# A three-layer transformer-like block on 8 cores: second expert layer in plain float32, biases as fp32r rows, shorter routing

## The chip, the cores and the metric

The kernel runs on the 8 NeuronCores of one Trainium2 chip, with no exchange between them. The time is that of the slowest core, in device microseconds (us). The engines of a core are named as in the profile: PE (TensorE, matrix products), PEld (its weight loads), DVE (VectorE), ACT (ScalarE), POOL (GpSimd) and SP (SyncE, which here only starts transfers). Each takes its instructions strictly in the order in which they were written, and waits on counters (semaphores) for the others.

## The reference

The input x has 4 sequences of 1024 tokens with 256 features. Three layers follow one another:

```
x = x + 0.5 * ffn(layernorm(x))
x = x + attn(layernorm(x))
x = x + 0.5 * ffn(layernorm(x))

ffn(x):   4 experts; gate = x @ gate_W + gate_b; top 2, softmax over them
          h   = relu(layernorm(x @ W1[e] + b1[e]) * g1[e] + be1[e])
          out = layernorm(h @ W2[e] + b2[e]) * g2[e] + be2[e]
          result = sum of the two chosen experts by weight, + x
attn(x):  q, k, v, a, g = projections of a normed x
          y = associative scan over time with a complex decay made from a
          result = (q * real(y) * silu(g)) @ wo
```

All four experts are computed for every token, and the two that were not chosen get the weight 0.

## The kernel before

A core takes one half of a sequence (512 tokens). For the scan it also needs the state at its start, so it computes the first ffn and the scan for all 1024 tokens that lie before and in its half. Tokens go in blocks of 256: four blocks through the first ffn (runs 0 to 3), four through the scan, and the two own blocks through the second ffn (runs 4 and 5).

**Exact products.** An fp32r operand is a float32 rounded to a short mantissa. A float32 product is made of three fp32r ones: each operand is split into a high part (a rounded copy) and a low part (the rest), and PE adds high x high, high x low and low x high into one bank (`exact_product`, L243 to L248). So every operand costs two elementwise passes ahead of its use: for x `x_high` on ACT and `x_low` on DVE; for the hidden state h `relu` on ACT (L602), `h_high` on DVE (L487) and `h_low` on DVE or POOL (L491); for the weights `weights_high` on ACT and `weights_low` on DVE (L1002, L1008), which also subtract the row means (`weight_means`).

**One run of an ffn.** `stats_x`, `norm_x`, `x_transpose`, the split of x; `gate_scores` and the routing on DVE (`scores`, `compare`, `route`, `route_end`: 17 small instructions that mostly wait for the one before); four steps `layer1(r, n)` of 6 fp32r matmuls with 512 columns and one bias matmul (three bf16 rows, L338); row norms by `squares_a` (ACT), `norm01` (ACT) and `norm23` (DVE, L481); `h_transpose` of each expert; `relu` and the split of h; four steps `layer2(r, n)` of one bias matmul with 512 columns (L390) and 12 fp32r matmuls with 256 columns; `squares_z`, `scale_z` (DVE, L508), and the mix of the experts on POOL or DVE (L541). `weights_transpose` and `shift` (L356, two matmuls) add the chosen be2.

**The scan.** `z_transpose` and its split, seven projections per own block (ar, ai, k, v, g, q and at the end o, by `out_product`), 12 fp32r matmuls each; then elementwise work for magnitude and angle, prefix scans on DVE (L781, L803), `gate_y`, the split of y by `y_high` (DVE, L832) and `y_low` (POOL, L960), and `add_out`.

**What sets the order.** One list of calls for each engine, written out by hand at the end of the kernel (PE from L1160, ACT from L1306, DVE from L1499, POOL from L1106, SP from L1068). Work of different runs is interleaved in them. Where PE would stand idle, `keep_busy` issues bf16 matmuls on zeros (L266). SP loads x by blocks, W1, W2, g2, be2 and the seven scan weights, mostly as rows of 1 KB.

## Time and profile before

| What | before |
|---|---|
| times of three runs | 229.57, 229.67, 229.87 us; median 229.67 us |
| span of the profiled execution, slowest core | 229.3 us |
| spans of the eight cores | 223.3 to 229.3 us |
| PE busy | 183.0 us (80%), 1113 instructions |
| DVE busy | 191.9 us (84%), 424 instructions |
| ACT busy | 152.0 us (66%), 459 instructions |
| POOL busy | 91.5 us (40%), 104 instructions |

The profile shows one execution on its slowest core, from the first to the last instruction. That span is 229.3 us; the runs' own times lie 0.3 to 0.6 us above it, so the profiled execution stands for the median of 229.67 us. Busy is the time in which an engine has at least one instruction under way. PE's matmuls overlap (one of 256 columns lasts 0.28 us and the next can start 0.12 us after it), so that PE can be nearly all busy and still have room; what it can do is read from the distance between starts.

### The profile page before, as it was taken

The numbers are of one execution on the slowest core, as the hardware profiler recorded it, in microseconds if no ns is written. First come the engines' busy times: TensorE is split into PE (matmuls) and PEld (weight loads), VectorE is DVE, ScalarE is ACT, GpSimd is POOL, SyncE is SP. The second block draws the span as 40 slices with busy tenths as digits, with TensorE's granted clock in tenths as the row PEclk, the third lists the DMA queues.
The fourth block names the chain that finished last, engine by engine and source line by source line (L and its number), as shares of the span: only waits on it lengthen the run. The fifth ranks groups of instructions, "written<-read, shape, count | busy, mean of one in ns | idle before, by whom it ended". The sixth has DMA issues, their size and how long they took to land.

```text
span 229.3 us, 3541 instructions; the slowest of 8 cores (223.3 to 229.3 us)
## 1 busy us (share of the span) xinstructions
PE 183.0 (80%) x1113; PEld 145.3 (63%) x1113; DVE 191.9 (84%) x424; ACT 152.0 (66%) x459; POOL 91.5 (40%) x104
## 2 busy tenths in 40 slices
PE   5269679899899899898999564691296999999790
PEld 3256357577767577786888454691285867668580
DVE  3288749798998999999999988999999776856985
ACT  3362568876986798697967759467560246788742
POOL 6600000136587518169849640452405310000991
PEclk9958775999999999999999999798578899999978
DMA  5589400000000000000000000000000000000002
GB/s 149 132 222 324 144 1 3 0 0 0 3 0 3 3 0 0 1 3 0 1 3 0 1 3 0 0 0 0 0 3 0 0 1 0 4 0 0 3 23 69
DMA packets 6650, 6.30 MB, mean 27 GB/s; under 512 B 1066, under 2 KB 6504, under 8 KB 6632
## 3 DMA queue, kind: packets, MB, share of 16 engines
q1 hardware_dynamic: 6520, 6.06, 9.2%
q8 instruction: 9, 0.15, 0.3%
q14 instruction: 9, 0.07, 0.1%
q10 hardware_dynamic: 16, 0.01, 0.0%
q0 software_dynamic: 96, 0.01, 0.0%
HBM read 5.54 MB, written 0.52 MB: 26 GB/s over the span
## 4 chain that ended last, share of the span: by engine, by line
DVE 34%; PE 20%; issue 4%; ACT 3%; DVEq 1%; ACTq 0%
PE bank L246 6%; DVE x L541 5%; PE bank L247 4%; PE bank L248 4%; DVE kvb L803 4%; DVE phi L781 3%; DVE kvc L803 3%; DVE shared L508 2%; PE bank L373 2%; DVE sqa L776 2%; DVE phi L788 2%; DVE hT_hi L487 2%; DVE hT_lo L491 1%; DVE sqa L786 1%; ACT junk L573 1%
## 5 line engine op out<-in xcount | busy, mean ns | idle before, releaser
L573 ACT ACTIVATE junk<-bank 128x256 bf16<-128x256 f32 x96 | 35.9, 383 | 21.1 <-PE bank L338 13.0
L246 PE MATMUL bank<-w_hi,hT_hi 128*128 128x256 f32 x96 | 30.0, 313 | 0.0
L247 PE MATMUL bank<-w_lo,hT_hi 128*128 128x256 f32 x96 | 27.3, 285 | 0.0
L248 PE MATMUL bank<-w_hi,hT_lo 128*128 128x256 f32 x96 | 27.3, 285 | 0.0
L246 PE MATMUL bank<-w_hi,xT_hi 128*128 128x512 f32 x48 | 22.8, 475 | 3.5 <-ACT shared L590 3.5
L266 PE MATMUL bank<-zeros 128*128 128x256 bf16 x160 | 22.9, 307 | 2.4 <-POOL zeros L1120 2.4
L602 ACT ACTIVATE shared<-bank,cols 128x256 f32<-128x256 f32 x48 | 23.8, 566 | 1.2 <-PE bank L373 1.1
L246 PEld LDWEIGHTS bank<-w_hi,hT_hi 128*128 128x128 f32 x96 | 18.5, 193 | 6.1 <-issue 6.1
L626 POOL TENSOR_TENSOR shared<-shared,alpha 128x256 f32<-128x256 f32 x7 | 5.6, 801 | 40.0 <-DVE alpha L531 36.2
L266 PEld LDWEIGHTS bank<-zeros 128*128 128x128 bf16 x160 | 17.0, 110 | 6.1 <-POOL zeros L1120 2.4
L247 PE MATMUL bank<-w_lo,xT_hi 128*128 128x512 f32 x48 | 20.0, 417 | 0.0
L248 PE MATMUL bank<-w_hi,xT_lo 128*128 128x512 f32 x48 | 19.9, 415 | 0.0
L573 ACT ACTIVATION_READ_ACCUMULATOR junk<-bank 128x1 f32 x96 | 19.7, 205 | 0.0
L247 PEld LDWEIGHTS bank<-w_lo,hT_hi 128*128 128x128 f32 x96 | 18.6, 194 | 0.0
L248 PEld LDWEIGHTS bank<-w_hi,hT_lo 128*128 128x128 f32 x96 | 18.6, 194 | 0.0
L508 DVE TENSOR_TENSOR shared<-bank,g2b 128x512 f32<-128x512 f32 x24 | 16.1, 683 | 2.5 <-ACT junk L573 2.4
L541 DVE SCALAR_TENSOR_TENSOR x<-shared,alpha,x 128x256 f32<-128x256 f32 x20 | 14.9, 745 | 1.1
L1064 POOL TENSOR_TENSOR w_ar_lo<-sqa,w_ar_hi 128x512 fp32r<-128x512 f32 x1 | 1.6, 1603 | 35.4 <-ACT w_ar_hi L1060 35.4
L481 DVE TENSOR_SCALAR shared<-bank,r_a 128x256 f32<-128x256 f32 x24 | 10.5, 478 | 5.7 <-ACT r_a L550 5.6
L246 PEld LDWEIGHTS bank<-w_hi,xT_hi 128*128 128x128 f32 x48 | 9.8, 204 | 8.5 <-issue 5.3
L373 PE MATMUL bank<-ident,shared 128*128 128x128 f32 x96 | 14.4, 289 | 0.0
L487 DVE CAST hT_hi<-shared 128x512 fp32r<-128x512 f32 x24 | 12.3, 524 | 1.8 <-ACT shared L602 1.7
(223 smaller groups left out, 571.0 us busy)
## 6 DMA issues: line engine op xcount, KB each, us to landing
shared<-in_L_ffn_W SPq DMA_DIRECT2D x8, 256.0 KB, 4.9
x<-in_x SPq DMA_DIRECT2D x4, 256.0 KB, 7.0
g2b<-in_L_ffn_g SPq DMA_DIRECT2D x1, 512.0 KB, 7.0
out_x<-x SPq DMA_DIRECT2D x4, 128.0 KB, 1.7
sqa<-in_L_attn_wa SPq DMA_DIRECT2D x1, 256.0 KB, 6.2
sqb<-in_L_attn_wa SPq DMA_DIRECT2D x1, 256.0 KB, 6.5
mag<-in_L_attn_wk SPq DMA_DIRECT2D x1, 256.0 KB, 6.7
phi<-in_L_attn_wv SPq DMA_DIRECT2D x1, 256.0 KB, 6.5
```

Of the source, the lines that this page charges most:

```text
L246: pe.matmul(out, lh, rh, start=first, stop=False, skip_group_check=True)
L247: pe.matmul(out, lh, rl, start=False, stop=False, skip_group_check=True)
L248: return pe.matmul(out, ll, rh, start=False, stop=last, skip_group_check=True)
L266: pe.matmul(bank[:, 0:PT], zeros[:, 0:P], zeros[:], start=True, stop=True, skip_group_check=True)
L373: m = pe.transpose(bank[:, h * PT + j * P:h * PT + (j + 1) * P], hn[r % 2][:, j, e * D + h * P:e * D + (h + 1) * P], ident[:])
L481: dve.tensor_scalar(hn[r % 2][:, j, e * D:(e + 1) * D], L1B[1][:, (e - 2) * D:(e - 1) * D], r_a[:, e:e + 1], None, ALU.mult).then_inc(S["n ...
L487: dve.tensor_copy(hT[0][:, e, :], hT32[:, e, :]).then_inc(S["hhi"], 1)
L508: dve.tensor_tensor(u[r % 2][:, j, at], ZB[n % 2][:], g2b[:, at], ALU.mult).then_inc(S["zfree"], 1)
L541: m = dve.scalar_tensor_tensor(xs, u[r % 2][:, j, e * D:(e + 1) * D], alpha[r % 2][:, j, e:e + 1], xs, ALU.mult, ALU.add)
L573: act.activation(junk[:, to + e, :], bank[:, e * D:(e + 1) * D], ACT.Square, accum_out=sums[:, e:e + 1]).then_inc(signal, 1)
L602: act.activation(hT32[:, e, h * PT:(h + 1) * PT], TB[e % 2][:, h * PT:(h + 1) * PT], ACT.Relu, scale=cols[:, n:n + 1], bias=cols[:, 8 + n: ...
L803: dve.tensor_tensor_scan(v[s][:, at], mag[s][:, at], v[s][:, at], start, ALU.mult, ALU.add)\
```

## The change

- **Layer 2 in float32.** `relu` writes one of two float32 buffers `hT`, W2 stays float32 with its means subtracted in place, and a `layer2` step is 4 float32 matmuls of 256 columns (L417) in place of 12 fp32r ones. `h_high`, `h_low` and the split of W2 are gone. The same is done to `out_product` (so `y_high` and `y_low` are gone) and to `shift`.
- **Biases as fp32r rows.** Sixteen rows hold the high parts and the low parts of the eight bias rows, and `pick` holds ones in the two rows wanted. A step's bias is 2 fp32r matmuls of 256 columns (L331) in place of one bf16 matmul of 512. The three transfers of the bias parts and POOL's chain ahead of them are gone; DVE makes the rows (`split_biases`), POOL the picks (`bias_picks`).
- **First block on unsplit weights.** Run 0 multiplies the float32 x (`x_full`) by W1 with only the means subtracted, so layer 1 of run 0 waits for no split; W1 is split later for runs 1 to 5. The second token half of run 0 goes to two other banks (`l1_bank`). The centring is shared by ACT (rows 0 and 1 of each half) and POOL (rows 2 and 3).
- **Shorter routing.** 11 instructions in place of 17: one difference and one comparison with a tiny tie-break, no split of the weights, and no copy at the end.
- **Inputs laid out per partition.** The host packs x, W1, W2 and the scan weights so that a partition's part is one piece (2 to 12 KB), and the small inputs into two arrays, which ACT's queue loads. PE no longer transposes g1, be1 and gamma.
- Two `warm_setup` calls (16 zero matmuls) ahead of the first layer 1 are gone, and `gate_scores(pe, 0)` goes behind `layer1(pe, 0, 1)`.

Otherwise the lists keep their order. The core of the diff:

```diff
+        def l1_bank(r, j, eh):
+
+            return ZB[eh] if r == 0 and j == 1 else L1B[eh]
+
+        def wait_xT(eng, r):
+
+            if r == 0:
+                eng.wait_ge(S["xhi"], 1)
+            else:
+                eng.wait_ge(S["xlo"], r)
...
+        def bias(pe, bank, layer, eh, first, last):
+
+            for e in range(2):
+                m = pe.matmul(bank[:, e * D:(e + 1) * D], pick[:, layer, 2 * eh + e, :], b_rows[:],
+                              start=first and e == 0, stop=last and e == 1, skip_group_check=True)
+            return m
+
         def layer1(pe, r, n):
 
             j, eh = n // 2, n % 2
             if n == 0:
-                pe.wait_ge(S["xlo"], r + 1)
+                wait_xT(pe, r)
             if r == 0:
-                pe.wait_ge(w_ready[0][eh], 2 * KT)
+                pe.wait_ge(w1_centred[eh], 2 * KT)
+            if r == 1:
+                pe.wait_ge(w1_ready[eh], 1)
             if r == BLOCKS and n == 0:
                 pe.wait_ge(A["flip"], BLOCKS)
             if r == BLOCKS and n == 1:
                 pe.wait_ge(A["ai_sq"], BLOCKS)
-            after(pe, S[("norm01", "norm23")[eh]], r * 4 + 2 * j)
-            bank, at = L1B[eh], slice(eh * BANK, (eh + 1) * BANK)
+            if r > 0:
+                pe.wait_ge(S[("norm01", "norm23")[eh]], r * 4 + 2 * j - (2 if r == 1 and j == 0 else 0))
+            bank = l1_bank(r, j, eh)
             for k in range(KT):
                 tok = slice(k * PT + j * P, k * PT + (j + 1) * P)
-                exact_product(pe, bank[:], part(xT[r % 2], slice(None), tok), part(w1, slice(None), k, at), k == 0, False)
-            if r == 0:
-                pe.wait_ge(bias_loaded, 16 * 3)
-            pe.matmul(bank[:], ones3[:], bias3[:, 0, 2 * eh:2 * eh + 2, :].rearrange("r e f -> r (e f)"),
-                      start=False, stop=True, skip_group_check=True).then_inc(S["l1"], 1)
+                if r == 0:
+                    pe.matmul(bank[:], x_full[:, tok], w1_raw[:, eh, k, :], start=k == 0, stop=False,
+                              skip_group_check=True)
+                else:
+                    exact_product(pe, bank[:], part(xT[r % 2], slice(None), tok), part(w1, slice(None), eh, k),
+                                  k == 0, False)
+            if r == 0 and n == 0:
+                pe.wait_ge(bias_split, 7)
+                pe.wait_ge(picks, 1)
+            bias(pe, bank, 0, eh, False, True).then_inc(S["l1"], 1)
...
+                pe.wait_ge(rows_loaded, 16)
             pe.wait_ge(S["wev"], r + 1)
             if r + 1 < BLOCKS:
                 pe.wait_ge(S["route"], (r + 1) * N_ROUTE + 1)
             for j in range(2):
-                m = pe.matmul(PG[:, j * D:(j + 1) * D], wT[:, j * P:(j + 1) * P], be2r[:],
+                m = pe.matmul(PG[:, j * D:(j + 1) * D], wT[:, j * P:(j + 1) * P], be2_rows,
...
-                pe.wait_ge(low_done[r][eh], 2)
+                pe.wait_ge(S["relu"], r * 8 + 4 * (eh + 1))
             if r == 0:
-                pe.wait_ge(w_ready[1][eh], 2 * KT)
+                pe.wait_ge(w2_centred[eh], 2 * KT)
             if r == BLOCKS and n == 0:
                 pe.wait_ge(A["gate"], BLOCKS - FIRST_OWN)
             if r == BLOCKS and n == 1:
                 pe.wait_ge(A["qsg"], BLOCKS - FIRST_OWN)
             after(pe, S["zfree"], r * 4 + n - 1)
             bank = ZB[n % 2]
-            pe.matmul(bank[:], ones3[:], bias3[:, 1, 2 * eh:2 * eh + 2, :].rearrange("r e f -> r (e f)"),
-                      start=True, stop=False, skip_group_check=True)
+            bias(pe, bank, 1, eh, True, False)
             for e in (2 * eh, 2 * eh + 1):
                 for h in range(KT):
                     tok = slice(h * PT + j * P, h * PT + (j + 1) * P)
-                    m = exact_product(pe, bank[:, (e % 2) * D:(e % 2 + 1) * D], part(hT, slice(None), e, tok),
-                                      part(w2, slice(None), h, slice(e * D, (e + 1) * D)), False,
-                                      e % 2 == 1 and h == KT - 1)
+                    m = pe.matmul(bank[:, (e % 2) * D:(e % 2 + 1) * D], hT[r % 2][:, e, tok],
+                                  w2[:, eh, h, (e % 2) * D:(e % 2 + 1) * D], start=False,
+                                  stop=e % 2 == 1 and h == KT - 1, skip_group_check=True)
...
             c.done(dve.tensor_reduce(smax[:], sc[:], AXX, ALU.max))
-            c.done(dve.tensor_tensor(cmp_gt[:], other, mine, ALU.is_gt))
-            c.link(dve.tensor_tensor(cmp_eq[:], other, mine, ALU.is_equal))
+            c.link(dve.tensor_tensor(lead[:], other, mine, ALU.subtract))
             c.done(dve.tensor_tensor(ssub[:], sc[:], smax[:].unsqueeze(2).to_broadcast([P, 2, E]), ALU.subtract))
-            c.link(dve.tensor_tensor(cmp_eq[:], cmp_eq[:], lower[:], ALU.mult))
+            c.done(dve.tensor_tensor(beats[:], lead[:], tie[:], ALU.is_gt))
...
-            c.link(dve.tensor_tensor(cmp_gt[:], cmp_gt[:], cmp_eq[:], ALU.add))
-            c.link(dve.tensor_reduce(rank[:], cmp_gt[:], AXX, ALU.add))
+            c = route_chain(dve, r, 6)
+            dve.wait_ge(S["route"], r * N_ROUTE + 6)
+            c.link(dve.tensor_reduce(rank[:], beats[:], AXX, ALU.add))
...
+            after(dve, S["alpha"], 2 * (r - 2))
+            after(dve, S["wtr"], r - 2)
+            c.done(dve.scalar_tensor_tensor(wgt[r % 3][:], sexp[:], 0.5, srec[:].unsqueeze(2).to_broadcast([P, 2, E]),
                                             ALU.mult, ALU.mult))
-            after(dve, S["wtr"], r)
-            c.link(dve.tensor_copy(whi[:], wnew[:]))
-            c.done(dve.tensor_copy(wsplit[:, :, 0:2 * E].rearrange("p j (r e) -> p j r e", r=2),
-                                   whi[:].bitcast(F32).unsqueeze(2).to_broadcast([P, 2, 2, E])))
-            c.done(dve.tensor_tensor(wsplit[:, :, 2 * E:3 * E], wnew[:], whi[:].bitcast(F32), ALU.subtract))
-
-        def route_end(dve, r):
-            c = route_chain(dve, r, N_ROUTE - 1)
-            after(dve, S["alpha"], 2 * (r - 1))
-            c.done(dve.tensor_copy(wgt[r % 2][:], wnew[:]))
...
-        def h_high(dve, r, e):
-
-            dve.wait_ge(S["relu"], r * 8 + 2 * e + 2)
-            dve.tensor_copy(hT[0][:, e, :], hT32[:, e, :]).then_inc(S["hhi"], 1)
-
-        def h_low(eng, r, e):
-            eng.wait_ge(S["hhi"], r * 4 + e + 1)
-            eng.tensor_tensor(hT[1][:, e, :], hT32[:, e, :], hT[0][:, e, :].bitcast(F32), ALU.subtract)\
-               .then_inc(low_done[r][e // 2], 1)
...
+            if r > 1:
+                act.wait_ge(S["l2"], (r - 2) * 4 + 2 * (e // 2 + 1))
             for h in range(KT):
                 n = e * KT + h
-                act.activation(hT32[:, e, h * PT:(h + 1) * PT], TB[e % 2][:, h * PT:(h + 1) * PT], ACT.Relu,
+                act.activation(hT[r % 2][:, e, h * PT:(h + 1) * PT], TB[e % 2][:, h * PT:(h + 1) * PT], ACT.Relu,
...
-                    m = exact_product(pe, scan_bank("o", b)[:, j * D:(j + 1) * D],
-                                      part(yT, slice(None), k, slice(j * P, (j + 1) * P)),
-                                      part(wp["o"], slice(None), k),
-                                      j == 0 and k == 0, j == 1 and k == KT - 1)
+                    m = pe.matmul(scan_bank("o", b)[:, j * D:(j + 1) * D],
+                                  kvc[b % 2][:, k * PT + j * P:k * PT + (j + 1) * P], wo_cols[:, k],
+                                  start=j == 0 and k == 0, stop=j == 1 and k == KT - 1, skip_group_check=True)
...
+        def wait_means(eng, layer, eh):
+            eng.wait_ge(prep[layer][eh], 2 * KT if (layer, eh) == (0, 0) else 2)
+
+        def centre_on_scalar(act, layer, eh, rows):
+            wait_means(act, layer, eh)
+            for at, mean in list(weight_rows(layer, eh))[rows]:
+                w = (w1_raw, w2)[layer][at]
+                act.activation(w, w, ACT.Identity, bias=mean).then_inc((w1_centred, w2_centred)[layer][eh], 1)
+
+        def centre(eng, layer, eh, rows):
+            wait_means(eng, layer, eh)
+            for at, mean in list(weight_rows(layer, eh))[rows]:
+                w = (w1_raw, w2)[layer][at]
+                eng.tensor_scalar(w, w, mean, 0.0, ALU.add, ALU.add).then_inc((w1_centred, w2_centred)[layer][eh], 1)
+
+        def weights_high(act, eh):
+            act.wait_ge(w1_centred[eh], 2 * KT)
+            act.activation(w1[0][:, eh], w1_raw[:, eh], ACT.Copy).then_inc(w1_high, 1)
+
+        def weights_low(dve, eh):
+            dve.wait_ge(w1_high, eh + 1)
+            dve.tensor_tensor(w1[1][:, eh], w1_raw[:, eh], w1[0][:, eh].bitcast(F32), ALU.subtract)\
+               .then_inc(w1_ready[eh], 1)
...
+        def split_biases(dve):
+
+            c = Chain(dve, bias_split, 7, 0)
+            dve.wait_ge(consts, 8)
+            dve.wait_ge(rows_loaded, 16)
+            c.done(dve.tensor_reduce(take_low[:], ident[0:4 * E, 2 * E:4 * E], AXX, ALU.add))
+            c.link(dve.tensor_reduce(bmean[:], b_raw, AXX, ALU.add))
+            c.link(dve.tensor_scalar(bmean[:], bmean[:], -1.0 / D, None, ALU.mult))
+            c.link(dve.tensor_scalar(b_low[:], b_raw, bmean[:], None, ALU.add))
...
+        def bias_picks(pool):
+
+            pool.wait_ge(consts, 8)
+            high, low = (ident[0:4 * E, i * 2 * E:(i + 1) * 2 * E].unsqueeze(2).to_broadcast([4 * E, 2 * E, P])
+                         for i in range(2))
+            pool.tensor_tensor(pick[:].rearrange("r l e t -> r (l e) t"), high, low, ALU.add).then_inc(picks, 1)
...
+                sp.dma_start(xp(pair), x_in[:, pair * 2 * D:(pair + 1) * 2 * D]).then_inc(x_loaded[pair], 16)
...
+                sp.dma_start((w1_raw, w2)[layer][:, eh].rearrange("p k f -> p (k f)"), (W1, W2)[layer][eh])\
+                  .then_inc(w_loaded[layer][eh], 16)
...
+            layer1(pe, 0, 0)
+            layer1(pe, 0, 1)
             gate_scores(pe, 0)
-            warm_setup(pe, 3)
-            warm_setup(pe, 4)
-            layer1(pe, 0, 0)
-            rows_transpose(pe)
-            layer1(pe, 0, 1)
```

On PE, a layer 2 step of run 0 begins before with the bias and goes on with threes of fp32r matmuls (the first 7 of its 13 rows stand here):

```order
L390 MATMUL bank<-bias,ones 128x512
L246 MATMUL bank<-w_hi,hT_hi 128x256
L247 MATMUL bank<-w_lo,hT_hi 128x256
L248 MATMUL bank<-w_hi,hT_lo 128x256
L246 MATMUL bank<-w_hi,hT_hi 128x256
L247 MATMUL bank<-w_lo,hT_hi 128x256
L248 MATMUL bank<-w_hi,hT_lo 128x256
```

and is now two bias matmuls and four float32 ones, with the transposes of the mix weights behind it as before:

```order
L331 MATMUL bank<-b_rows,pick 128x256 x2
L417 MATMUL bank<-w,hT 128x256 x4
L368 MATMUL bank<-ident,wgt 4x128 x2
L396 MATMUL bank<-ident,shared 128x128 x8
```

The split products of h are gone, and nothing else moved at this place. On DVE, between `norm23` and the first mix weights of run 1, there stood two high parts, two low parts of h and the head of the routing:

```order
L481 TENSOR_SCALAR shared<-bank,r_a 128x256 x2
L487 CAST hT_hi<-shared 128x512
L491 TENSOR_TENSOR hT_lo<-shared,hT_hi 128x512
L487 CAST hT_hi<-shared 128x512
L491 TENSOR_TENSOR hT_lo<-shared,hT_hi 128x512
L451 TENSOR_TENSOR cmp_gt<-cmp_gt,cmp_eq 128x32
L452 TENSOR_REDUCE rank<-cmp_gt 128x8
L454 SCALAR_TENSOR_TENSOR sexp<-rank,sexp 128x8
L455 TENSOR_REDUCE sden<-sexp 128x2
L456 RECIPROCAL srec<-sden 128x2
L457 SCALAR_TENSOR_TENSOR wnew<-sexp,srec 128x8
L460 CAST whi<-wnew 128x8
```

and now, to the add of the shift behind it:

```order
L495 TENSOR_SCALAR shared<-bank,r_a 128x256 x2
L474 TENSOR_REDUCE rank<-beats 128x8
L476 SCALAR_TENSOR_TENSOR sexp<-rank,sexp 128x8
L477 TENSOR_REDUCE sden<-sexp 128x2
L478 RECIPROCAL srec<-sden 128x2
L481 SCALAR_TENSOR_TENSOR wgt<-sexp,srec 128x8
L501 TENSOR_TENSOR x<-x,bank 128x512
```

The four passes over h went, and with them the first step and the casts of the routing; L495 is the old L481. On ACT, the list between the first means of W1 and the first softmax was

```order
L991 ACTIVATE junk,wmeans<-shared 128x256 x4
L561 ACTIVATE xT_hi<-bank 128x512
L1002 ACTIVATE w_hi<-shared,wmeans 128x256 x4
L548 ACTIVATE ln_x<-mv_x,eps 128x2
L550 ACTIVATE r_x<-ln_x 128x2
L1002 ACTIVATE w_hi<-shared,wmeans 128x256 x4
L569 ACTIVATE sexp<-ssub 128x8
L1019 ACTIVATE cols<-bank 128x18
```

and is now

```order
L975 ACTIVATE junk,wmeans<-shared 128x256 x4
L565 ACTIVATE shared<-bank 128x512
L984 ACTIVATE shared<-shared,wmeans 128x256 x2
L552 ACTIVATE ln_x<-mv_x,eps 128x2
L554 ACTIVATE r_x<-ln_x 128x2
L984 ACTIVATE shared<-shared,wmeans 128x256 x2
L994 ACTIVATE w_hi<-shared 128x1024 x2
L573 ACTIVATE sexp<-ssub 128x8
```

The eight rounded copies of 256 columns became four centrings of 256 (L984) and two rounded copies of 1024 (L994); the second pair of centrings stands behind the statistics of the second block (L552, L554), as the second four copies did.

## Rows read from the trace of the kernel before

**Rows 1.** Busy time of each engine in five stretches, with instruction counts and granted clock.
```profile
core 2: us, PE busy (x) PEld busy (x) DVE busy (x) ACT busy (x) POOL busy (x), PEclk, DMA share, GB/s
0.00:43.60 43.60, 30.81 (x132) 21.38 (x132) 27.98 (x92) 23.19 (x78) 7.21 (x23) 0.80 0.46 128
43.60:117.00 73.40, 70.13 (x451) 55.79 (x452) 69.01 (x149) 59.28 (x201) 42.37 (x43) 1.00 0.01 1
117.00:176.10 59.10, 36.91 (x278) 33.45 (x276) 56.25 (x89) 38.68 (x66) 26.19 (x22) 0.88 0.00 1
176.10:212.40 36.30, 35.25 (x202) 26.98 (x202) 25.56 (x73) 22.60 (x82) 4.04 (x4) 0.95 0.00 1
212.40:229.30 16.90, 9.95 (x56) 7.72 (x54) 13.06 (x24) 8.26 (x35) 11.67 (x14) 0.84 0.10 32
```

**Rows 2.** The page's part 2: DMA rate in 40 equal slices of the span.
```profile
GB/s 149 132 222 324 144 1 3 0 0 0 3 0 3 3 0 0 1 3 0 1 3 0 1 3 0 0 0 0 0 3 0 0 1 0 4 0 0 3 23 69
```

**Rows 3.** Waits of PE between 43.6 and 117 us: total, times, longest.
```profile
PE bank L390 <- DVE shared L508: 2.6, 3, 1.0
PE bank L246 <- ACT shared L590: 1.0, 1, 1.0
PE bank L246 <- DVE flip L758: 0.6, 1, 0.6
```

**Rows 4.** PE in order of time, 88.1 to 90.1 us: start, duration, engine, line, instruction.
```profile
88.16 0.39 PE L390 MATMUL bank<-bias,ones 3*128 3x512 bf16 x1
88.47 0.38 PE L246 MATMUL bank<-w_hi,hT_hi 128*128 128x256 f32 x1
88.70 0.28 PE L247 MATMUL bank<-w_lo,hT_hi 128*128 128x256 f32 x1
...
89.87 0.27 PE L248 MATMUL bank<-w_hi,hT_lo 128*128 128x256 f32 x1
90.08 0.39 PE L390 MATMUL bank<-bias,ones 3*128 3x512 bf16 x1
```

**Rows 5.** Groups by line, DVE, 43.6 to 117 us: count, busy us, mean ns, idle before.
```profile
L487 DVE CAST hT_hi<-shared 128x512 fp32r<-128x512 f32 x15 | 8.5, 582 | 0.2 <-ACT shared L602 0.2
L491 DVE TENSOR_TENSOR hT_lo<-shared,hT_hi 128x512 fp32r<-128x512 f32 x9 | 7.1, 801 | 0.0
```

**Rows 6.** All engines in order of time, the first 34 us.
```profile
9.24 0.42 ACT L991 ACTIVATE junk<-shared 128x256 bf16<-128x256 f32 x1 [3.97 <-DMA shared<-in_L_ffn_W]
...
11.27 0.76 DVE L408 BATCH_NORM_STATS2 st_x<-x 128x6 f32<-128x256 f32 x2 [4.30 <-DMA x<-in_x]
11.33 1.69 ACT L1002 ACTIVATE w_hi<-shared,wmeans 128x256 fp32r<-128x256 f32 x4
...
15.63 3.25 DVE L1008 SCALAR_TENSOR_TENSOR w_lo<-shared,wmeans,w_hi 128x256 fp32r<-128x256 f32 x8
...
18.30 0.78 PE L246 MATMUL bank<-w_hi,xT_hi 128*128 128x512 f32 x1
...
20.55 0.50 PE L246 MATMUL bank<-w_hi,xT_hi 128*128 128x512 f32 x1
```

**Rows 7.** All engines in order of time, 28 to 50 us: the end of the start.
```profile
43.59 0.50 PE L246 MATMUL bank<-w_hi,xT_hi 128*128 128x512 f32 x1 [1.04 <-ACT shared L590]
```

**Rows 8.** DVE at 139 us, and DVE and POOL at 163 us, in order of time.
```profile
139.45 0.69 DVE L776 SCALAR_TENSOR_TENSOR sqa<-flip,sqa 128x512 f32<-128x512 f32 x1
...
163.18 0.41 DVE L832 CAST yT_hi<-kvc 128x512 fp32r<-128x512 f32 x1
...
163.67 1.26 POOL L960 TENSOR_TENSOR yT_lo<-kvc,yT_hi 128x512 fp32r<-128x512 f32 x1 [1.30 <-DVE yT_hi L832]
163.68 1.80 DVE L776 SCALAR_TENSOR_TENSOR sqa<-flip,sqa 128x512 f32<-128x512 f32 x1
```

**Rows 9.** PE in order of time, the last 17 us.
```profile
212.99 0.38 PE L390 MATMUL bank<-bias,ones 3*128 3x512 bf16 x1 [0.42 <-DVE hT_lo L491]
...
216.46 0.37 PE L390 MATMUL bank<-bias,ones 3*128 3x512 bf16 x1 [0.85 <-DVE shared L508]
```

427 lines of the change are left out of this document (149 added, 278 removed).

## Prediction

> **What bounds the kernel now.** I read the busy time of the engines stretch by stretch first, then the waits of PE in the fullest stretch, then single rows in order of time. The reader is to see that the bound changes four times [rows 1].
>
> - 0 to 43.6 us is a chain: no engine is busy for three quarters of it (PE 30.8, DVE 28.0, ACT 23.2), and PE's granted clock is 0.80 on the mean. The loads run at 132 to 324 GB/s in their first four slices and are over by some 29 us [rows 2].
> - 43.6 to 117 us (73.4 us) belongs to PE: 70.1 us busy. Its waits that count are 2.6 + 1.0 + 0.6 = 4.2 us [rows 3]. DVE, with 69.0 us busy, is nearly as full, and so half of those waits are for it.
> - 117 to 176.1 us (59.1 us) is DVE's: 56.3 us busy, PE 36.9.
> - 176.1 to 212.4 us (36.3 us) is PE's again: 35.3 us busy, DVE 25.6.
> - The last 16.9 us alternate between PE, DVE and POOL, each at under 80%.
>
> So work taken from DVE is worth its length only in the third stretch. In the second and fourth only what shortens PE's own list, or a wait of PE, counts.
>
> **The unknown price: one float32 matmul.** The trace has float32 operands only in transposes, no float32 product. An fp32r matmul of 256 columns takes 0.117 us from start to start: from 88.70 to 89.87 lie ten of them [rows 4]. A layer 2 step lasts 90.08 - 88.16 = 1.92 us [rows 4]; twelve such matmuls are 1.40, so the bf16 bias of 512 columns with its switches costs 0.52. The low end for a float32 matmul is one pass, 0.117. The kernel itself needs three fp32r products for a float32 one and drops low x low; with it there would be four. I take four, 4 x 0.117 = 0.47 us, since full products cannot need fewer than the kernel's three and the fourth is the only one left. The upper end lets nothing overlap and adds the whole duration of a first matmul, 0.38 [rows 4]: 0.85 us.
>
> The trace, by itself, shows only the price of one pass. The Trainium skill, page "FP8 and Floating Point Precision", section "TensorE Precision Notes", says that true FP32 goes through the array in four passes, low x low among them. By it a step has 16 passes where it had 12, which speaks against this change on PE; by three passes the layer 2 step below would come to 1.64 us, less than before. No row of before decides between them.
>
> **Middle, 43.6 to 117 us.** Layer 2 step: 4 x 0.466 + 2 bias matmuls x 0.117 = 2.10 against 1.92, +0.18. Sixteen of them: +2.9. Layer 1 step: its six products stay, its bias goes from 0.52 (layer 2's price, taken for it too) to 0.23: -0.28, ten of them -2.8. `shift` has two float32 matmuls for two fp32r: 2 x 0.35 = +0.7, three times +2.1. DVE loses `h_high`, 15 x 0.58 = 8.5 us, and `h_low`, 9 x 0.80 = 7.1 us [rows 5]; with the routing and the splits of W2 perhaps 20 us by my estimate. Since PE is the bound, all of that lies beside its work; its worth is PE's waits, of which I take 3.5 of 4.2 away. Sum: +2.9 - 2.8 + 2.1 - 3.5 = -1.3 us. What is late next is PE itself; ACT, with 59.3 us busy, has 14 us of room. At 117 us, where the bound passes to DVE, the scan's first elementwise work can be further ahead: -0.6, and no more, since it starts from PE's projections.
>
> **The start.** The first layer 1 product stands at 18.30 us and the second step at 20.55 [rows 6]. What holds them is the split of W1: ACT has the means from 9.24 (it had waited 3.97 for the transfer), its rounded copies of the first half at 11.33 (0.42 each), and DVE the low parts from 15.63, 3.25 us for eight [rows 6], because DVE must first do the second block's statistics and means. Afterwards the first step needs only four centrings: two on ACT, 11.33 + 0.84 = 12.2, and two on POOL. POOL takes 1.26 us for 512 columns of a tensor operation [rows 8], so about 0.65 for 256: 1.3 from 11.0. The first step starts near 12.4 us. The second needs DVE's means, which stand behind the seven instructions of the bias rows (these run while the load is still under way), then ACT's centring, which stands behind the second block's `rstd_x`, thus behind `stats_x(1)` at 11.27 [rows 6]: 11.27 + 0.76 for the statistics + about 0.8 for the small instructions behind them, by my estimate, + ACT's 0.84 and the gaps between engines give 15 to 16 against 20.55, so -5. The transfers in pieces of 2 to 12 KB may come in sooner (the rate was 132 in one slice and 324 in another [rows 2]); I count nothing for them but put them in the range. ACT's later work on W2 is four centrings instead of eight copies, half of 8 x 0.42 = 3.4 us, of which I count 1.3. Against it stands float32 in layer 1 of run 0: per step two matmuls of 512 columns at 8 x 0.117 = 0.93 for six at 2 x 0.117 = 0.23, +0.47, less 0.28 for the bias, four times +0.8. -5 - 1.3 + 0.8 = -5.5 us, which must arrive at 43.59, where PE's last wait of this kind ended on ACT [rows 7]. Bounds: -1, if ACT's queue or PE at half clock eats it, and -9, if the loads land 3.5 us sooner as well.
>
> A collision that the trace shows works the other way: the same DVE instruction takes 0.69 us alone and 1.80 beside POOL's 1.26 us operation [rows 8]. The page "SBUF — State Buffer" of the Trainium skill says of the port pair shared by VectorE and GpSimd that it is an exclusive lock, under which the loser stands still; the trace agrees, since 1.80 - 0.69 = 1.11 is nearly POOL's 1.26. By that rule each of POOL's eight new centrings could stop DVE for its 0.65 us, 5.2 us in all, where DVE had been alone.
>
> **The scan, 117 to 176.1 us.** `y_high` goes from DVE (0.41) and `y_low` from POOL, with the collision it makes: 1.80 - 0.69 = 1.1 [rows 8]. Sum -1.5 us, all on the bound.
>
> **176.1 to 212.4 us.** Layer 1: eight steps, -2.2. Layer 2 of run 4: 4 x 0.18 = +0.7. `out_product` once with four float32 matmuls for twelve: 4 x 0.468 - 12 x 0.117 = +0.46. `shift` +0.7. Waits -0.3. Sum -0.7 us.
>
> **The tail.** The first layer 2 step of the last part waits 0.42 us for a low part of h at 212.99, another 0.85 for DVE's `scale_z` at 216.46 [rows 9]. High and low part cost 0.58 + 0.80 [rows 5] per expert between `relu` and the product, and DVE has these no more to do ahead of `scale_z`. The two waits are 1.27; with part of the 1.38 us of one expert's split, 0.9, I take -2.2, and +0.4 for the longer steps that now lie open: -1.8 us.
>
> **Sum.** -5.5 - 1.3 - 0.6 - 1.5 - 0.7 - 1.8 = -11.4 us. The profiled span of 229.3 becomes 217.9, and with the 0.4 us by which the runs' times lie above their spans 218.3 us, on the scale of the median 229.67.
>
> **The rivals.**
>
> - **A: a float32 matmul is cheap**, about 0.23 us. For it: nothing in the trace but that one pass is 0.117; against it: the kernel's own three products. Then 64 float32 matmuls of the middle give back 15 us, but ACT's 59.3 us busy [rows 1] with its waits stops it near 66: 6 us beyond my sum there, 2.5 in the fourth stretch, 0.7 in the tail. About 209 us.
> - **B: the start gives almost nothing.** ACT's queue is in order, so its centring of the second half waits for the second block's load (11.27), PE works at a clock of 0.80 on the mean and four passes at the lower level of 1.2 GHz cost twice what I count, and POOL's centrings stop DVE. The start then gives 1 instead of 5.5: 222.8 us, from 220.5 to 226. For it speaks that 43.6 us hold no full engine, so that another wait takes over at once.
> - **C: slower, because float32 on PE is dearer.** The place is PE's stretches. Some 110 float32 matmuls of 256 columns lie on PE's path (64 in layer 2 of the middle, 32 in layer 2 of runs 4 and 5, the rest `out_product` and `shift`). The gain of 11.4 is used up at 11.4 / 110 = 0.10 above 0.47: from 0.57 us on the kernel is slower. At the upper end of 0.85 it is 0.38 x 110 = 42 us over the forecast, about 260 us. Against it: weight loads overlap products in the rows of now (PEld's 55.8 us in the middle beside PE's 70.1).
> - **D: nothing moves**, the gains off the path: 229.7 us. It needs all six terms to fail.
>
> **Chances and range.** Forecast 0.57, A 0.12, B 0.22, C 0.07, D 0.02. The range of 8 in 10 is 210.5 to 225.5: it leaves out C, D, the far part of B and the better half of A. From these cases: faster by over 0.2% (the size a measurement of this kernel can tell from no change) 0.90, within 0.2% 0.02, slower 0.08.
>
> **What would show it.** The distance between two L417 matmuls: 0.47 right, 0.23 is A, over 0.57 is C. Two L331 matmuls in 0.25 us. The first layer 1 product (L354) near 12.4 and its second step near 15.5, and the first product of layer 1 of run 1's later half near 38 instead of 43.6; if the first come early and the latter doesn't, it is B. In the middle PE with 1 us of waits and DVE with under 50 us busy. No DVE row of 1.8 us where L776 collided with POOL in the scan. No wait for a part of h in the last 17 us. The prediction is wrong in kind if ACT or DVE, not PE, is full in the middle, or if PE waits there more than before.

## The result, and the profile after

The changed kernel takes 249.18 us (median of five runs, 248.83 to 253.88) against 229.76 for the kernel before: a ratio of 1.083, with a 95% interval of 1.081 to 1.085. It is 8% slower. 218.3 us were forecast, and the range ended at 225.5: the prediction was wrong, in its sign and by 31 us. In some executions of any of these kernels part of the cores runs at a lower clock and the time is longer, as in the one of 253.88 us; the ratios and their intervals leave such executions out, the medians hold them.

The same five stretches as [rows 1], cut at the corresponding places (the first layer 1 product of run 1's second half at 50.9 us, the norm of z for the scan's second block at 129.3, the transpose of run 4's x at 187.0, the first layer 2 step of run 5 at 231.4). The view is the busy time by stretch of the changed kernel, on its slowest core; columns as there.

```profile
core 0: us, PE busy (x) PEld busy (x) DVE busy (x) ACT busy (x) POOL busy (x), PEclk, DMA share, GB/s
0.00:50.90 50.90, 34.71 (x114) 20.78 (x114) 22.41 (x67) 21.97 (x71) 12.32 (x22) 0.73 0.34 109
50.90:129.30 78.40, 77.77 (x408) 61.56 (x409) 46.67 (x108) 59.32 (x202) 28.68 (x35) 1.00 0.00 1
129.30:187.00 57.70, 40.62 (x285) 36.68 (x283) 54.14 (x88) 38.50 (x64) 25.00 (x21) 0.84 0.00 1
187.00:231.40 44.40, 43.83 (x193) 33.53 (x194) 17.12 (x48) 22.52 (x81) 2.89 (x3) 0.82 0.00 1
231.40:247.50 16.10, 10.86 (x49) 7.95 (x47) 9.89 (x19) 8.43 (x35) 9.61 (x14) 1.00 0.10 33
```

| stretch | before, us | after, us | forecast | measured |
|---|---|---|---|---|
| start | 43.6 | 50.9 | -5.5 | +7.3 |
| middle | 73.4 | 78.4 | -1.3 | +5.0 |
| hand-over and scan | 59.1 | 57.7 | -2.1 | -1.4 |
| fourth stretch | 36.3 | 44.4 | -0.7 | +8.1 |
| tail | 16.9 | 16.1 | -1.8 | -0.8 |

The two sums are -11.4 forecast and +18.2 measured. What DVE was to lose, it lost: 150.2 us busy where it had 191.9. The reader is to look at the clock column: the middle ran at 1.00 in both kernels, but the start fell from 0.80 to 0.73 and the fourth stretch from 0.95 to 0.82. Three different things thus stand behind +18.2: the start, the length of PE's list in the middle, and the clock.

**PE's list in the middle.** From the changed kernel's PE in order of time; columns as in [rows 4].

```profile
88.19 0.50 PE L331 MATMUL bank<-b_rows,pick 16*128 16x256 f32 x2
88.62 1.99 PE L417 MATMUL bank<-w,hT 128*128 128x256 f32 x8
90.54 0.50 PE L331 MATMUL bank<-b_rows,pick 16*128 16x256 f32 x2
90.97 1.99 PE L417 MATMUL bank<-w,hT 128*128 128x256 f32 x8
```

A float32 matmul stands in the profile as two records, so that four of them are "x8". From 88.62 to 90.54 they take 1.92 us, 0.48 each, near the estimate of 0.47. (Taken singly, the records stand 0.216 us apart, 0.43 for a matmul, but for the first with 0.32 and the last with 0.31.) But the two fp32r bias matmuls ahead of them take 0.43 us where 0.23 was forecast, and the bf16 one of before took 0.31 (88.16 to 88.47 in [rows 4]). A step is 2.35 us, not 2.10.

Adding up, over the same piece of PE's list in both kernels (from the first layer 2 step of run 0 to the last of run 3, identical work), the distance from each start to the next by what the instruction does, waits apart:

| us, one core | before | after | float32 layer 2 alone (`b_l2`) |
|---|---|---|---|
| products of layer 2 | 23.4 | 27.5 | 27.6 |
| bias matmuls | 6.9 | 9.8 | 7.0 |
| `shift` | 1.5 | 2.5 | 1.2 |
| products of layer 1, scan, gate | 22.2 | 22.8 | 22.8 |
| transposes | 7.7 | 7.4 | 7.4 |
| waits | 3.2 | 0.6 | 0.0 |
| sum | 65.0 | 70.6 | 65.9 |

**The start.** The changed kernel on core 0, engines in order of time, first 44 us.

```profile
7.34 0.75 DVE L430 BATCH_NORM_STATS2 st_x<-x 128x6 f32<-128x256 f32 x2 [7.34 <-DMA x<-in_x]
...
11.50 2.30 POOL L990 TENSOR_SCALAR shared<-shared,wmeans 128x256 f32<-128x256 f32 x2 [7.44 <-ACT junk L975]
...
13.95 2.65 PE L354 MATMUL bank<-shared 128*128 128x512 f32 x4
...
18.01 1.98 PE L354 MATMUL bank<-shared 128*128 128x512 f32 x4 [0.99 <-ACT shared L984]
...
24.03 3.62 PE L354 MATMUL bank<-shared 128*128 128x512 f32 x4
...
28.30 3.78 PE L354 MATMUL bank<-shared 128*128 128x512 f32 x4
...
34.26 0.87 DVE L495 TENSOR_SCALAR shared<-bank,r_a 128x256 f32<-128x256 f32 x2 [6.55 <-ACT r_a L554]
...
35.05 0.68 DVE L450 TENSOR_TENSOR xT_lo<-bank,xT_hi 128x512 fp32r<-128x512 f32 x1
...
35.79 0.37 PE L322 MATMUL bank<-gw,xT_hi 128*128 128x8 f32 x1 [2.80 <-DVE xT_lo L450]
...
39.55 2.04 PE L379 MATMUL bank<-row_pack,wT 4*128 4x256 f32 x4 [1.90 <-DVE sc L455]
...
43.14 0.78 PE L249 MATMUL bank<-w_hi,xT_hi 128*128 128x512 f32 x1
```

The first step did begin earlier, at 13.95 against 18.30, and the second at 18.01 against 20.55 [rows 6]. Then the gain is lost twice. The third and fourth step (24.03 and 28.30) take 3.6 and 3.8 us, nearly double the 1.98 of the second: PE is at its lower level of 1.2 GHz (granted clock 0.50 from 23 to 32 us, and again from 36 to 46). And DVE's list now has the low part of run 1's x behind the norm of run 0's second half (L495), which waits 6.55 us until PE has finished these very steps and ACT has the scale of the norm (`r_a`) from them; PE, in its turn, waits 2.8 us for that low part, and another 1.9 for the scores.

In the kernel before, DVE made that low part first and the norm 8 us later (its core 2):

```profile
27.95 0.69 DVE L427 TENSOR_TENSOR xT_lo<-bank,xT_hi 128x512 fp32r<-128x512 f32 x1
...
36.41 0.87 DVE L481 TENSOR_SCALAR shared<-bank,r_a 128x256 f32<-128x256 f32 x2
```

So the sentence of the section on the change that the lists otherwise keep their order does not hold for DVE in the start: `x_low(dve, 1)` and `scores(dve, 1)` moved behind `norm23(dve, 0, 1)`, and so did the low parts of W1, which had been made from 15.63 us on [rows 6].

### The profile page after: what moved, and what is told of

Same layout as the page of the kernel before. It is cut to its first block and busy times, and to the rows that moved or that the text cites. A ratio compares the mean times of both kernels' runs of the same rounds, so it can differ in the third digit from the quotient of the medians.

```text
span 247.5 us, 3259 instructions; the slowest of 8 cores (238.6 to 247.5 us)
## 1 busy us (share of the span) xinstructions
PE 207.8 (84%) x1044; PEld 160.5 (65%) x1044; DVE 150.2 (61%) x328; ACT 150.7 (61%) x451; POOL 78.5 (32%) x93
## 5 line engine op out<-in xcount | busy, mean ns | idle before, releaser
L577 ACT ACTIVATE junk<-bank 128x256 bf16<-128x256 f32 x96 | 35.8, 380 | 36.9 <-PE bank L331 23.1
L417 PE MATMUL bank<-w,hT 128*128 128x256 f32 x192 | 47.9, 392 | 0.0
L417 PEld LDWEIGHTS bank<-w,hT 128*128 128x128 f32 x192 | 34.5, 189 | 7.0
L249 PE MATMUL bank<-zT_hi,wp_hi 128*128 128x256 f32 x80 | 26.1, 327 | 6.1 <-ACT scratch L863 5.1
L512 DVE TENSOR_TENSOR shared<-bank,g2b 128x512 f32<-128x512 f32 x24 | 16.4, 686 | 16.9 <-ACT junk L577 16.8
L495 DVE TENSOR_SCALAR shared<-bank,r_a 128x256 f32<-128x256 f32 x24 | 10.5, 478 | 25.7 <-ACT r_a L554 25.6
L331 PEld LDWEIGHTS bank<-b_rows,pick 16*128 16x128 f32 x96 | 15.0, 193 | 17.1 <-issue 16.1
L602 ACT ACTIVATE hT<-bank,col_pack 128x256 f32<-128x256 f32 x48 | 23.8, 565 | 2.5 <-PE bank L396 2.5
L331 PE MATMUL bank<-b_rows,pick 16*128 16x256 f32 x96 | 24.7, 341 | 0.0
L250 PE MATMUL bank<-zT_lo,wp_hi 128*128 128x256 f32 x80 | 24.6, 308 | 0.0
L251 PE MATMUL bank<-zT_hi,wp_lo 128*128 128x256 f32 x80 | 24.6, 307 | 0.0
L249 PEld LDWEIGHTS bank<-zT_hi,wp_hi 128*128 128x128 f32 x80 | 17.3, 216 | 7.1 <-ACT scratch L863 5.3
L250 PEld LDWEIGHTS bank<-zT_lo,wp_hi 128*128 128x128 f32 x80 | 17.4, 218 | 0.1
L251 PEld LDWEIGHTS bank<-zT_hi,wp_lo 128*128 128x128 f32 x80 | 17.4, 217 | 0.0
```

Source lines behind the costliest of these rows:

```text
L249: pe.matmul(out, lh, rh, start=first, stop=False, skip_group_check=True)
L250: pe.matmul(out, lh, rl, start=False, stop=False, skip_group_check=True)
L251: return pe.matmul(out, ll, rh, start=False, stop=last, skip_group_check=True)
L331: m = pe.matmul(bank[:, e * D:(e + 1) * D], pick[:, layer, 2 * eh + e, :], b_rows[:], start=first and e == 0, stop=last and e == 1, skip_g ...
L417: m = pe.matmul(bank[:, (e % 2) * D:(e % 2 + 1) * D], hT[r % 2][:, e, tok], w2[:, eh, h, (e % 2) * D:(e % 2 + 1) * D], start=False, stop=e ...
L495: dve.tensor_scalar(hn[r % 2][:, j, e * D:(e + 1) * D], l1_bank(r, j, 1)[:, (e - 2) * D:(e - 1) * D], r_a[:, e:e + 1], None, ALU.mult).the ...
```

## The experiments

All of them are timed with runs of the kernel before on the same chip; its median was 230.23, 230.16 and 229.88 us in the three groups. For every kernel I read three lengths off PE on all eight cores: the time at which the first bias matmul of layer 2 begins ("start"), from there to the last layer 2 step of run 3 ("middle"), and from the first layer 1 product of run 4 to the last layer 2 step of run 5 ("end"). Between middle and end lies the piece with the rest of the scan and the transpose of run 4's x; it is given where it counts.

| kernel | us | ratio (interval) | start, median of 8 cores | middle | end |
|---|---|---|---|---|---|
| before | 229.8 | 1 | 45.6 | 64.8 to 65.0 | 39.9 to 41.4 |
| after | 249.2 | 1.083 (1.081 to 1.085) | 52.7 | 70.6 | 48.0, one core 43.5 |
| `a_order` | 244.4 | 1.061 (1.056 to 1.066) | 49.4 | 70.6 | 43.4 to 48.1 |
| `a_warm` | 244.9 | | 50.5 | 70.6 | 43.4 to 48.1 |
| `a_exit` | 242.4 | 1.055 (1.048 to 1.061) | 52.4 | 70.6 | 43.4, all cores |
| `a_owx` | 237.6 | 1.034 (1.029 to 1.040) | 47.5 | 70.6 | 43.4, all cores |
| `a_three` | 241.7 | 1.045 (1.034 to 1.057) | 51.8 | 65.8 | 41.6 to 46.2 |
| `a_bias` | 238.5 | 1.037 (1.030 to 1.044) | 50.0 | 67.8 | 42.1 to 44.0 |
| `a_owx_bias` | 232.1 | 1.010 (1.006 to 1.014) | 46.2 | 67.8 | 42.1, all cores |
| `b_l2` | 230.3 | 1.000 (0.997 to 1.004) | 45.3 | 65.9 | 41.1 |
| `b_out_cmp` | 230.7 | 1.004 (1.001 to 1.007) | 44.5 | 63.2 | 41.4 to 43.3 |
| `b_warm` | 226.0 | 0.984 (0.981 to 0.988) | 42.5 | 64.8 | 39.9 to 41.4 |
| `b_l2_cmp_warm` | 226.5 | 0.985 (0.981 to 0.990) | 42.3 | 65.9 | 41.1 |
| `b_best` | 224.9 | 0.980 (0.976 to 0.983) | 42.3 | 65.9 | 41.1 |

The kernels with a are made from the changed one, those with b from the one before.

**DVE's order in the start, `a_order`.**

```diff
             norm23(dve, 0, 0)
-            weight_means(dve, 1, 0)
             route(dve, 0)
-            norm23(dve, 0, 1)
             x_low(dve, 1)
             weights_low(dve, 0)
             weights_low(dve, 1)
+            weight_means(dve, 1, 0)
             weight_means(dve, 1, 1)
+            norm23(dve, 0, 1)
             scores(dve, 1)
```

> The changed kernel with three groups of calls moved on DVE in the start: the low part of x of run 1 and the two low parts of W1 go ahead of the norm of run 0's second half, the means of W2 behind them, and the scores of run 1 ahead of nothing but small work. Theory 1 (the start is lost to DVE's order: the low part of x waits behind a norm that waits for four layer 1 steps, and PE waits 2.8 us and 1.9 us for it): 5 to 6 us less than the changed kernel, about 243.5 us, and layer 1 of run 1 starts near 37 us instead of 43.1. Theory 2 (the start is lost to PE's clock, which falls between 23 and 32 us since the idle stretches are no longer filled): at most 1.5 us less, 247.7 to 249 us.

Measured 244.36 us, a fall of 0.022 in the ratio, some 5 us. Layer 1 of run 1 starts at 34.5 to 37.7 us over the cores (39.0 to 43.1 in the changed kernel), as theory 1 said. Its time is near theory 1 too. The start as a whole shortened by 3.2 us (52.7 to 49.4, medians), less than the layer 1 of run 1 had come forward: on core 0 these layer 1 steps run at a granted clock of 0.50 from 34 to 47 us. On the slowest core of each profiled execution (core 0 in both) the start falls by 4.5 us (54.9 to 50.4) and the piece between middle and end by 1.0 (66.6 to 65.6), while middle and end stay (70.6 and 48.0): these are the 5 us. The mending puts the low part of x ahead of the norm again, as in the kernel before, so theory 1 is shown, though not as the whole loss.

**Zero matmuls in the start, `a_warm`.**

```diff
             gate_scores(pe, 0)
+            warm_setup(pe, 3)
+            warm_setup(pe, 4)
             x_transpose(pe, 1)
             layer1(pe, 0, 2)
             layer1(pe, 0, 3)
             weights_transpose(pe, 0)
+            warm_setup(pe, 5)
+            warm_setup(pe, 6)
```

> The changed kernel with four blocks of 8 zero matmuls more on PE: two behind the gate scores of run 0 and two behind the transposes of its mix weights. Theory 2 (the clock): the layer 1 steps at 24 and 28 us take 2.0 us each instead of 3.6 and 3.8, and what follows keeps the full clock: 4 to 7 us less, 242 to 245 us. Theory 1 (DVE's order): the two steps shorten by at most 3.5 us together, the wait for the low part of x stays: 246 to 249 us.

Measured 244.86 us (too few comparable runs for an interval). On its slowest core, 6, the granted clock is 1.00 from 12 to 34 us, where it was 0.50 from 23 to 32 in the changed kernel; it falls at 34, after PE has waited 2.7 us for the scores.

```profile
core 6: us, PE busy (x) PEld busy (x) DVE busy (x) ACT busy (x) POOL busy (x), PEclk, DMA share, GB/s
12.00:34.00 22.00, 17.10 (x82) 9.87 (x80) 13.56 (x36) 11.22 (x37) 5.30 (x6) 1.00 0.42 134
34.00:48.00 14.00, 14.00 (x43) 10.46 (x44) 5.97 (x23) 7.65 (x25) 2.07 (x3) 0.52 0.00 1
```

The start gives 2.1 us on the median, not 4 to 7 (3.6 from slowest core to slowest core), so theory 2 explains a part, and PE still waits 1.1 us for the low part of x and 2.7 for the scores. Neither theory alone is right: both losses are there.

**Zero matmuls ahead of run 4, `a_exit`.**

```diff
             warm_scan(pe, 13)
+            warm_scan(pe, 14)
+            warm_scan(pe, 15)
+            warm_scan(pe, 16)
             x_transpose(pe, 4)
```

> The changed kernel with three blocks of 8 zero matmuls more ahead of the transpose of run 4's x, where PE is idle for 3 us and the granted clock falls to 0.50 for 17 us on seven of eight cores. Theory (the idle is what lowers the clock there): the clock stays 1.00 from there, the stretch from layer 1 of run 4 to the last layer 2 step takes 43.4 us on every core instead of 48.0, and the time falls by 4 to 4.6 us to about 245 us. Rival (the clock falls whatever PE does): no change, 248.5 to 250 us.

Measured 242.43 us, 6.7 below the changed kernel; the end takes 43.4 us on all eight cores. The busy time in the same piece, first of the changed kernel on its slowest core:

```profile
core 0: us, PE busy (x) PEld busy (x) DVE busy (x) ACT busy (x) POOL busy (x), PEclk, DMA share, GB/s
184.00:187.00 3.00, 0.00 (x0) 0.00 (x0) 2.97 (x5) 0.00 (x0) 1.52 (x2) 0.84 0.00 0
187.00:203.00 16.00, 15.97 (x50) 12.44 (x51) 6.12 (x17) 3.83 (x14) 2.72 (x2) 0.50 0.01 1
203.00:206.00 3.00, 3.00 (x14) 2.18 (x13) 2.15 (x7) 1.43 (x7) 0.00 (x0) 0.99 0.00 0
```

and of `a_exit` on the same core:

```profile
180.00:184.00 4.00, 3.70 (x34) 3.06 (x32) 4.00 (x6) 0.00 (x0) 1.44 (x2) 1.00 0.02 4
184.00:200.00 16.00, 15.46 (x82) 11.52 (x82) 9.78 (x28) 6.79 (x27) 2.81 (x2) 1.00 0.00 0
```

In the changed kernel PE stands idle from 184 to 187; then it is busy without a gap for 16 us, and yet at 1.2 GHz: 50 matmuls where the other does 82. The theory held in so far as filling the idle stretch kept the level at 1.00 on all eight cores. The idle stretch by itself does not decide: core 3 of the changed kernel has one of 3.14 us at the same place and stays at 1.00, and so do four cores of `a_warm` with 3.3 to 3.4 us.

The end explains 4.6 of the 6.7 us. Another 1.8 lie just ahead of it, between the transpose of run 4's x and its layer 1 (first the changed kernel, then `a_exit`, both core 0):

```profile
187.03 1.12 PE L300 MATMUL bank<-ident,xf 128*128 128x128 f32 x4 [3.04 <-DVE xf L442]
...
192.06 0.77 PE L249 MATMUL bank<-w_hi,xT_hi 128*128 128x512 f32 x1
```

```profile
184.11 0.66 PE L300 MATMUL bank<-ident,xf 128*128 128x128 f32 x4 [0.41 <-DVE xf L442]
...
187.31 0.48 PE L249 MATMUL bank<-w_hi,xT_hi 128*128 128x512 f32 x1
```

The same instructions take 5.03 us at the lower level and 3.20 at the upper one. The two together are 6.4 us that the clock cost here.

**All three mendings, `a_owx`.** The three diffs above in one kernel.

> The changed kernel with all three mendings: DVE's order in the start, four blocks of zero matmuls in the start, three ahead of run 4. If the start and the clock are the only parts lost beside the steps of the middle, what is left over the kernel before is 6 us of the middle (15 layer 2 steps at 2.35 instead of 1.92 us) and 2 of the second ffn, less 1.5 of the scan and 2 of the start: 234 to 236 us. Rival (the losses share a cause and one mending takes them all): as the best one of them alone, 243 to 245 us.

Measured 237.57 us. The losses don't share one cause: together the mendings take 11.6 us, and the best one alone 6.7. It stays 1.6 us above the upper end of the expected range, and the place is the start again, for which 2 us less than before were expected: 47.5 instead of the 45.6 of the kernel before. On the slowest core, 2, PE waits 1.8 us for the scores of run 1, and its two layer 1 steps behind, at 36.3 and 39.9 us, run at the lower level once more.

**Three fp32r matmuls in place of a float32 one, `a_three`.**

```diff
-                    m = pe.matmul(..., hT[r % 2][:, e, tok], w2[...], start=False, stop=...)
+                    for i in range(3):
+                        m = pe.matmul(..., hT[r % 2][:, e, tok], w2r[...], start=False, stop=...)
```

> The changed kernel with each float32 matmul of layer 2 replaced by three fp32r ones of the same operands, rounded once (so the products are of fp32r precision; no high and low parts are made, and DVE has nothing more to do than in the changed kernel). If a float32 matmul costs four times an fp32r one and PE is the bound, a step falls from 2.35 to about 1.87 us: 16 steps of the middle give 7.5 us, the eight of runs 4 and 5 another 2 to 3: about 239.5 us. Rival (the middle is held by ACT and DVE as much as by PE): 3 us less or under, 246 us or above.

Measured 241.66 us, the middle 65.8 instead of 70.6. A step of this kernel (core 1):

```profile
86.58 0.50 PE L332 MATMUL bank<-b_rows,pick 16*128 16x256 f32 x2
87.01 1.68 PE L419 MATMUL bank<-w2r,hT 128*128 128x256 f32 x12
88.53 0.60 PE L655 MATMUL bank<-ident,z 128*128 128x128 f32 x4
```

Layer 2's products fall from 27.5 to 23.5 us, that is by 4.0 us over 15 steps, 0.27 a step. Three passes for four would be 0.47 by the pitch of 0.117. But within a row a float32 matmul takes 0.43 us and not 4 x 0.117, so that four of them are 0.33 us above twelve fp32r ones, and both kinds pay some 0.2 us more for their first and last matmul (in [rows 4] the twelve take 1.61 us, not 1.40). So the float32 products cost 4 of the 5.6 us by which the middle is longer than before. The expected 7.5 was too much, the rival's 3 too little.

**One bf16 bias matmul, `a_bias`.** Three rows of zeros as operands, so the biases' values are left out.

```diff
-            for e in range(2):
-                m = pe.matmul(bank[:, e * D:(e + 1) * D], pick[:, layer, 2 * eh + e, :], b_rows[:], ...)
-            return m
+            return pe.matmul(bank[:], zeros[0:3, 0:P], zeros2[0:3, :], start=first, stop=last, ...)
```

> The changed kernel with the two fp32r bias matmuls of a step replaced by one bf16 matmul of 512 columns on three rows of zeros (the biases' values are left out). The trace of the changed kernel has 0.43 us from the first bias matmul to what follows, that of the kernel before 0.32. If this is on PE's path: 0.11 us for each of 40 steps, 4 to 5 us less, about 244.5 us. Rival (the pair costs no more than its two passes of 0.117 and the rest is the switch to other operands, which stays): within 1 us of the changed kernel.

Measured 238.46 us, over 10 us below the changed kernel. Its steps (core 0):

```profile
93.21 0.39 PE L331 MATMUL bank<-zeros 3*128 3x512 bf16 x1
93.53 1.99 PE L415 MATMUL bank<-w,hT 128*128 128x256 f32 x8
95.45 0.38 PE L331 MATMUL bank<-zeros 3*128 3x512 bf16 x1
```

The bias takes 0.32 us instead of 0.43, and the middle, with 23 of them, shortened by 2.8 us, as the trace promised. The rest goes with the clock: the end takes 42.1 to 44.0 us over the cores, the start 50.0, and core 0 spends 13 of the first 50 us at 0.50, where core 0 of the changed kernel spends 26. The rival is refuted, and the estimate was half of the gain. That the rest is the clock's is borne out by the next run; why the pair's absence shortens the stretches at the lower level was not tried.

**Mendings and bf16 bias, `a_owx_bias`.** The diffs of `a_owx` and `a_bias`; the biases' values are left out.

> The changed kernel with the three mendings (DVE's order, zero matmuls in the start, zero matmuls ahead of run 4) and one bf16 matmul on three rows of zeros in place of the two fp32r bias matmuls (the biases' values are left out). If the bias pair costs 0.11 us on PE's path per step and the rest of its effect alone was the clock's: 2.8 us less in the middle, 1.4 behind the scan, 0.5 in the start than the mended kernel: 232.5 to 233.5 us. Rival (the bias pair also acts on the clock where PE is already kept busy): below 231 us.

Measured 232.09 us, 5.5 below `a_owx`. With PE kept busy, the bias pair is worth 2.8 us in the middle, 1.3 in the end and 1.3 in the start, not 10.

**Float32 layer 2 alone, `b_l2`.**

```diff
-                    m = exact_product(pe, bank[...], part(hT, slice(None), e, tok), part(w2, slice(None), h, ...), ...)
+                    m = pe.matmul(bank[...], hT[r % 2][:, e, tok], w2[:, h, e * D:(e + 1) * D], start=False, ...)
...
-                act.wait_ge(low_done[r - 1][e // 2], 2)
+            if r > 1:
+                act.wait_ge(S["l2"], (r - 2) * 4 + 2 * (e // 2 + 1))
```

(with every `h_high`, `h_low` and the split of W2 gone.)

> The kernel before with layer 2 alone in float32 (h and W2 unsplit, biases, start, routing and out product as they were). Theory 1 (PE is the bound and a float32 matmul costs four passes for three): the products of a step go from 1.61 to 1.92 us, the middle becomes 4 to 5 us longer less what the waits for parts of h gave (1 to 2 us), the second ffn 2 us longer: 4 to 6 us more than the kernel before, 234 to 236 us. Rival (DVE's relief of 22 us is worth more than the fourth pass): at or below the kernel before, 228 to 230 us.

Measured a ratio of 1.0005 (0.997 to 1.004): no difference that can be told. Theory 1 was wrong in its sum, 4 to 6 us too high. Here are the middle's waits and a step.

```profile
PE bank L246 <- ACT shared L593: 1.0, 1, 1.0
```

```profile
87.89 0.39 PE L390 MATMUL bank<-bias,ones 3*128 3x512 bf16 x1
88.21 1.99 PE L395 MATMUL bank<-w,hT 128*128 128x256 f32 x8
90.13 0.38 PE L390 MATMUL bank<-bias,ones 3*128 3x512 bf16 x1
```

The step is 2.24 us, 0.32 above [rows 4], as theory 1 had it; but of the waits of [rows 3] only the one of 1.0 us for ACT is left. The table above has the account: products +4.2, waits -3.2, middle +0.9 to +1.2, against a piece between middle and end that is 1.0 us shorter and an end shorter by 0.3 on the slower cores. That 0.3 is partly the clock's: on five cores of the kernel before the granted clock falls to 0.50 near 217 us and the end takes 41.4, on the other three it does not and the end takes 39.9; in `b_l2` it falls on none, and the end takes 41.1 on all. So the longer products, DVE's relief and 1.5 us less lost to the clock cancel, and the changed kernel's loss does not lie in its headline part taken alone.

**Out product in float32 and the short comparison, `b_out_cmp`.**

```diff
-                    m = exact_product(pe, scan_bank("o", b)[...], part(yT, ...), part(wp["o"], ...), ...)
+                    m = pe.matmul(scan_bank("o", b)[...], kvc[b % 2][...], wo_cols[:, k], ...)
...
-            c.done(dve.tensor_tensor(cmp_gt[:], other, mine, ALU.is_gt))
-            c.link(dve.tensor_tensor(cmp_eq[:], other, mine, ALU.is_equal))
-            c.link(dve.tensor_tensor(cmp_eq[:], cmp_eq[:], lower[:], ALU.mult))
+            c.link(dve.tensor_tensor(cmp_eq[:], other, mine, ALU.subtract))
+            c.done(dve.tensor_tensor(cmp_gt[:], cmp_eq[:], lower[:], ALU.is_gt))
```

> The kernel before with two of the small parts alone: the out product in float32 (no high and low part of y) and the comparison of the routing by one difference. The stretch of the scan, which DVE bounds, loses the cast of 0.41 us and the collision of 1.1 us: 1 to 1.5 us less than the kernel before, 228.3 to 228.8 us. Rival (PE is waited for behind it, and its four float32 matmuls take back 0.46 us of it, in the exit at the lower clock twice that): within 0.3 us of the kernel before.

Measured a ratio of 1.0038 (1.001 to 1.007): slower by 0.4%, where 0.5% less was expected. The middle is 1.8 us shorter on every core, which was not in the expectation: PE's waits there fall from 3.2 us to 1.5. The piece behind it, in which the 1 to 1.5 us were expected, takes 67.2 to 68.1 us, before 67.0 to 68.1. There PE is idle for 2.4 to 4.0 us ahead of run 4 (before 1.3 to 2.4), the granted clock falls on all eight cores instead of five, and from the transpose of run 4's x to its layer 1 it takes up to 5.0 us instead of 4.3; on two cores the end takes 43.3 us instead of 41.4. So in this execution the clock took back what the parts gave. What they bring where PE is kept busy is seen in the last two runs.

**The clock of the kernel before, `b_warm`.**

```diff
             x_transpose(pe, 1)
+            warm_setup(pe, 5)
+            warm_setup(pe, 6)
             layer1(pe, 0, 2)
             layer1(pe, 0, 3)
             weights_transpose(pe, 0)
+            warm_setup(pe, 7)
```

and the three calls of `a_exit`.

> The kernel before with more zero matmuls on PE and nothing else: two blocks of 8 behind the second x transpose, one behind the first transposes of the mix weights, three ahead of run 4. Theory (idle PE stretches of 2 to 3 us lower the granted clock on some cores in the start and the exit, and this costs the slowest core up to 3 us in the start and 1.5 us in the exit): 3 to 4.5 us less than the kernel before, 225.5 to 227 us. Rival (the clock costs the kernel before nothing on the path): within 1 us of 229.8 us.

Measured 225.98 us, 1.6% below the kernel before. The start falls from 45.6 to 42.5 us (median); over the cores it had lain between 42.9 and 47.3 and now lies between 41.4 and 43.0. The piece between middle and end falls from 68.1 to 67.1 on the five cores where the clock had fallen ahead of run 4. The end did not give the expected 1.5: it stays at 41.4 on seven cores, where the clock now falls near 212 us, and is 39.9 on the one where it does not. So the kernel before also lost some 4 us to the clock that these calls give back, most of it in the start. The row of granted clock in 40 slices of the kernel before, then that of this kernel:

```profile
PEclk9958775999999999999999999798578899999978
```

```profile
PEclk9959979999999999999999999599589999999887
```

**Adding float32 layer 2, `b_l2_cmp_warm`.** The diffs of `b_l2`, of the comparison and of `b_warm`.

> The kernel before with float32 layer 2, the routing's comparison by one difference, and the zero matmuls of the run above. If the parts add up (float32 layer 2: +1.0 in the middle, -1.1 in the scan, -0.3 behind it; comparison: up to -1.8 in the middle; zero matmuls -3 to -4): 223.5 to 226 us. Rival (the comparison gains only PE's waits, which float32 layer 2 has already removed): 225.5 to 227 us.

Measured 226.53 us: as the rival said, the middle is the 65.9 of `b_l2`. The comparison had gained waits of PE that were gone already.

**The out product too, `b_best`.** The run above with the out product of `b_out_cmp`.

> As the run above, with the out product in float32 too (no high and low part of y). If DVE's 0.41 and the collision of 1.1 us lie on the path of the scan: 1 to 1.5 us less than the run above. Rival (the out product of the third block has slack there and the four float32 matmuls cost 0.46 us on PE): within 0.5 us of it.

Measured 224.88 us, a ratio of 0.980 (0.976 to 0.983): the fastest kernel of the study, 24 us below the changed one. From the last layer 2 step of the middle to layer 1 of run 4 it takes 64.9 us on every core, where the run above had 66.0 to 66.5: -1.3, as forecast for the cast and the collision.

## Why the prediction was wrong, point by point

Of the 29.6 us between the sum forecast and the sum measured, 12.8 lie in the start, 8.8 in the fourth stretch, 6.3 in the middle and 1.7 in the rest.

- **What bounds the kernel**: right for the middle (PE, with DVE behind it) and the scan (DVE). The clock was read as a mean of a stretch (0.80, 0.95) and not as something that the change could move. This step failed in the start and in the fourth stretch.
- **Float32 matmul 0.47 us**: near (0.48 over a step; 0.43 within a row, as two records of 0.216, and 0.2 more for the first and the last of a step). The Trainium skill, page "FP8 and Floating Point Precision", section "TensorE Precision Notes", has four passes for it; the trace agrees nearly, since 0.43 is 3.7 times the 0.117 of an fp32r one. Rival A (a cheap float32 matmul) and rival C (0.57 or more) fell.
- **Layer 2 step +0.18**: it was +0.43. The term that was mis-sized is the bias, two fp32r matmuls at their pitch of 0.117; they take 0.43 us, 0.22 and 0.21, and each stands next to a matmul of another kind. In the kernel before, 0.52 was booked on the bias by subtracting twelve pitches from the step, and so the gaps between unlike matmuls were booked on it as well. Its own share is 0.31; the other 0.21 stands at the first product (0.23 to the next start instead of 0.117) and at the last (0.21), and the float32 products have it too.
- **Layer 1 step -0.28**: it was about +0.10 (83.60 to 85.59 for a step against 82.75 to 84.64). The same mistake, with its sign turned: in the middle, -2.8 was forecast for the layer 1 biases, and all bias matmuls together gave +2.9 us.
- **`shift` +2.1 in the middle**: +1.0 over the piece that the table covers.
- **Waits of PE -3.5**: -2.7 over the piece of the table. Near in size, and it is what pays for most of the fourth pass (`b_l2`). Of the 4.2 us of waits in [rows 3] 3.2 were for DVE, not half.
- **The start -5.5**: +7.3. The first product came at 13.95, not 12.4: POOL's centring takes 1.15 us for 256 columns, not 0.65, and starts at 11.50, not 11.0, when ACT has the means. That is 1.5 us. (The first x also arrives at 7.34 us instead of 3.57, but the first product does not wait for it: it starts when POOL ends at 13.80.) The step that failed is the next: "which must arrive at 43.59". I carried the gain over 25 us of the lists without following DVE's there, although the order had moved the low part of x behind a norm that waits for PE's fourth step (`a_order`: 3.2 us), and I priced no loss of clock there, although two blocks of zero matmuls went (`a_warm`, with four blocks at other places, gives 2.1 us; the removal of the two was not tried apart).
- **The scan -1.5 and hand-over -0.6**: -1.4 together. The 1.5 is borne out by `b_best` (-1.3). That the rest gave nothing is not shown: `b_l2`, which keeps the old out product, has the piece between middle and end 1.0 us shorter, and in the changed kernel the lower level ahead of run 4 takes 1.8 us back. With PE kept busy in both kernels the piece is 2.3 us shorter (67.1 in `b_warm`, 64.8 in `a_exit`).
- **176 to 212 us, -0.7**: +8.1. From the transpose of run 4's x to the first layer 2 step of run 5 the changed kernel takes 44.8 us on core 0 and 38.5 on core 3 and in `a_exit`, where the level stays at 1.00: 6.3 us are the clock. The kernel before lost 1.0 us to it in the same way (36.9 on core 2, 35.8 on core 1). The 2.7 us between 38.5 and 35.8 are the same steps of 2.35 and 2.0 us.
- **The tail -1.8**: -0.8.
- **Rival B** named the start as the place where the gain could vanish, with the lower level and in-order waits as its means, but let it end at 222.8 us; it had no case in which the start becomes longer. **Rival C**, the slower one, had the wrong price.

The collision of DVE and POOL had no part in the loss of the start: DVE's instructions beside POOL's centrings take as long as elsewhere (the statistics of x 0.42 us each at 15.5 us beside one, 0.43 at 7.3 us without).

What stays open: with all mendings and a bf16 bias, layer 2 still begins at 46.2 us, 3.7 later than in `b_warm` with its old start. Part is the wait for the scores and the lower level behind it; how much the later arrival of x and POOL's slower centring add was not tried apart. Nor was it tried what the fp32r bias pair does to the clock, why cores with the same idle stretch differ, or what decides whether PE stays at the lower level for 3.5 us (the kernel before, core 2, from 176 us) or for 14 to 18.

## What to carry to other kernels

Where a change shortens another engine's work, look at what PE does in the gaps that arise: ahead of run 4 PE's idle stretch had been 1.3 to 2.4 us over the cores and became 2.9 to 3.6, on seven of eight cores it was followed by 14 to 18 us at half clock, and three blocks of zero matmuls, which cost nothing since PE was idle, gave back 6.4 us. Price an instruction that is to be replaced by the distance from its own start to the next, not by what is left of a step when the others' pitch is taken off. And when a step is sped up at the head of an in-order list, follow every engine's list to the next place where all of them meet, before its gain is written into the sum.

## What the runs showed of the hardware

- A float32 matmul of 256 columns appears as two records 0.216 us apart and takes 0.43 us within a row of its like; an fp32r one takes 0.117. The first and the last of a row stand 0.1 us further from the next start: 12 fp32r ones take 1.61 us, and the 4 float32 ones with the same products and one more take 1.92.
- A pair of fp32r matmuls on 16 rows ahead of float32 ones takes 0.43 us, one bf16 matmul with twice the columns 0.31.
- POOL takes 1.15 us to add a column of means to 128x256 float32, though 1.26 for a tensor operation on twice the columns [rows 8].
- The clock level of a core after an idle stretch differs between cores of one and the same execution: with the same list, core 3 of the changed kernel ran from 187 to 203 us at 1.00, core 0 at 0.50, after idle stretches of 3.1 and 3.0 us, and that alone made the one 4.5 us shorter in the end than the other, and 1.8 us just ahead of it.
- POOL's adding of a column of means to 128x256 float32 does not lengthen DVE's instructions beside it (0.42 against 0.43 us), while a POOL operation on two tensors of 128x512 does (0.69 to 1.80 us in [rows 8]).
